# Router columns as weights, and the joints between the feed-forward stages rearranged, in a two-layer vision tower

## What was changed

In the routing the eight router columns become the stationary operand: one product gives 8 x 256 logits, ScalarE copies them, and TensorE turns them back. The counting of places takes operands typed F32R, and comes one step later. Fillers are put in at five places. The deviations of the first 16 tiles for the last stage are taken at the end of the feed-forward instead of at the start of the last stage, and waits for deviations move. In the last stage VectorE takes the first rows between two copies of weights.

```diff
@@ banded_attention, TensorE
             pipelined(pe, BATCH, body)
+            keep_warm(nc, ps[:, QB, :], ident, 3)
             pe.wait_ge(z["pc_ready"], 1)
...
             last.then_inc(z["yc_ps"], 1)
+            keep_warm(nc, ps[:, QB, :], ident, 2)
@@ routed_experts
+    lgT = sb("ex_lgT", [NE, 2, 2 * P])
-    sel = sb("ex_sel", [P, TILES, NE])
+    sel_r = sb("ex_sel", [P, TILES, NE], F32R)
+    sel = sel_r[:, :, :].bitcast(F32)
+    before_r = sb("ex_before_r", [P, P], F32R)
+    ones_r = sb("ex_ones_r", [P, P], F32R)
@@ ScalarE
+            def logits(u):
+                act.wait_ge(z["lt_ps"], u + 1)
+                if u >= 2:
+                    act.wait_ge(z["lg_ps"], u - 1)
+                cols = P if u == BATCH else 2 * P
+                cp(lgT[:, u % 2, 0:cols], ps[0:NE, LT, 0:cols], ACT.Copy).then_inc(z["lt_ready"], 1)
...
+                if u == 0:
+                    act.wait_ge(z["const_ready"], 1)
+                    cp(before_r[:, :], before[:, :], ACT.Copy).then_inc(z["rank_const"], 1)
+                    cp(ones_r[:, :], ones[:, :], ACT.Copy).then_inc(z["rank_const"], 1)
+                if u >= 1:
+                    logits(u - 1)
+            logits(BATCH)
@@ TensorE
             def gate(u):
                 pe.wait_ge(z["xs_ready"], u + 1)
+                cols = P if u == BATCH else 2 * P
+                for k in range(KC):
+                    last = mm(ps[0:NE, LT, 0:cols], w["wr"][:, k, :], xs[:, u % 2, k, 0:cols], start=(k == 0),
+                              stop=(k == KC - 1))
+                last.then_inc(z["lt_ps"], 1)
+
+            def turn_logits(u):
+                pe.wait_ge(z["lt_ready"], u + 1)
...
                 for t in range(1 if u == BATCH else 2):
-                    for k in range(KC):
-                        last = mm(ps[:, bank, (at + t) * NE:(at + t + 1) * NE], xs[:, u % 2, k, t * P:(t + 1) * P],
-                                  w["wr"][:, k, :], start=(k == 0), stop=(k == KC - 1))
+                    last = nc.tensor.transpose(ps[:, bank, (at + t) * NE:(at + t + 1) * NE],
+                                               lgT[:, u % 2, t * P:(t + 1) * P], ident[0:NE, 0:NE])
...
-                mm(..., before[:, :], sel[:, lo:hi, :]...)
+                mm(..., before_r[:, :], sel_r[:, lo:hi, :]...)
...
-                    last = mm(..., ones[:, :], bc(sel[:, t, :], 1, rest), ...)
+                    last = mm(..., ones_r[:, :], bc(sel_r[:, t, :], 1, rest), ...)
-            RANKED = (1, 2, 4, 6, 8)
+            RANKED = (2, 3, 5, 7)
             turn(0)
             for u in range(BATCH + 1):
                 if u < BATCH:
                     turn(u + 1)
+                if u >= 1:
+                    turn_logits(u - 1)
                 gate(u)
                 if u in RANKED:
                     ranks(RANKED.index(u))
+            turn_logits(BATCH)
+            ranks(len(RANKED))
@@ feed_forward, GpSimd
             for u in range(TILES - 3, TILES):
+                if u == TILES - 1:
+                    pool.wait_ge(z["xn_ready"], TILES)
+                    pool.wait_ge(z["summed"], TILES - 1)
+                    s.base, s.n = s.before + 3 * u + ROUNDED * parts_before(u), 0
+                    reciprocal_deviation(nc, pool, mem, s, (slice(0, CLS),))
+                    shift(nc, pool, mem, s, (slice(0, CLS),))
+                    s.before += s.n
                 body(u, u % 2)
@@ ScalarE
             centred(1, 1)
-            act.wait_ge(z["norm_ready"], 2)
             act.wait_ge(z["columns_in"], 16)
             turned(0, 0)
             turned(1, 1)
+            act.wait_ge(z["norm_ready"], 2)
@@ VectorE
+                if not more:
+                    finish(u - 1, 1 - p)
+                    s.wait()
+                    for t in range(CLS):
+                        nc.vector.bn_aggr(mem["mv"][:, t, :], mem["bn"][:, t, :]).then_inc(z["summed"], 1)
                 sums(u, p)
-                if not first:
+                if more and not first:
                     finish(u - 1, 1 - p)
...
-            aggregate(nc, mem)
+            aggregate(nc, mem, range(CLS, TILES))
@@ TensorE
+            keep_warm(nc, ps[:, YB, :], ident, 3)
             turn(0, 0)
             turn(1, 1)
             pe.wait_ge(z["f1_in"], 16)
+            keep_warm(nc, ps[:, YB, :], ident, 1)
             hidden(0, 0)
             pe.wait_ge(z["f2_in"], 16)
             pipelined(pe, TILES, body)
+            keep_warm(nc, ps[:, XB, :], ident, 5)
@@ quantised_ffn, GpSimd
-            for some in (slice(0, 2), slice(2, TILES)):
-                reciprocal_deviation(nc, pool, mem, s, (some,))
-                shift(nc, pool, mem, s, (some,))
-                pool.sem_inc(z["norm_ready"], 1)
+            reciprocal_deviation(nc, pool, mem, s, (slice(CLS, TILES),))
+            shift(nc, pool, mem, s, (slice(CLS, TILES),))
+            pool.sem_inc(z["norm_ready"], 1)
@@ ScalarE
-            act.wait_ge(z["norm_ready"], 1)
             centred(0, 0)
             centred(1, 1)
-            act.wait_ge(z["norm_ready"], 2)
...
             rows(0)
+            act.wait_ge(z["norm_ready"], 1)
             centred(2, 0)
@@ VectorE
-            for j in range(9):
-                if j % 2:
...
+            weights(1)
             rows(0, 0)
+            for j in (3, 5, 7):
+                weights(j)
             rows(1, 1)
@@ TensorE
             pe.wait_ge(z["wt_dve"], 4)
+            keep_warm(nc, ps[:, YB, :], ident, 2)
```

More of the change, by code:

```diff
@@ L1099, in routed_experts @@
     XB, GB, UB, TB, YB = 0, 2, 4, 6, 7
+    LT = 2
     x_rows, y_rows = d["x_rows"], d["y_rows"]
-    names = ("norm_ready", "pst", "vst", "fetched", "xn_ready", "x_ps", "xs_ready", "lg_ps", "const_ready", "d_ready",
+    names = ("norm_ready", "pst", "vst", "fetched", "xn_ready", "x_ps", "xs_ready", "lg_ps", "const_ready", "d_ready", "lt_ps", "lt_ready", "rank_const",
              "ex_ready", "sel_ready", "rank_ps", "rank_read", "placed", "owned", "scattered", "scattered_first", "xt_ps", "xt_ready", "g_ps", "u_ps",
@@ L1182, in _ @@
                 if u >= 2:
-                    act.wait_ge(z["lg_ps"], u - 1)
+                    act.wait_ge(z["lt_ps"], u - 1)
                 cols = BATCH if u == BATCH else 2 * P
@@ L1248, in choose @@
                     dve.wait_ge(z["const_ready"], 1)
-                s(tt(sel[:, lo:hi, :], lr[:, lo:hi, 0:NE], bc(valid[:, lo:hi], 2, NE), ALU.mult))
+                s(tt(sel_r[:, lo:hi, :], lr[:, lo:hi, 0:NE], bc(valid[:, lo:hi], 2, NE), ALU.mult))
                 s.wait()
@@ L1481, in ranks @@
                     pe.wait_ge(z["rank_read"], g)
-                mm(ps[:, RB, lo * NE:hi * NE], before[:, :], sel[:, lo:hi, :].rearrange("p t e -> p (t e)"),
+                else:
+                    pe.wait_ge(z["rank_const"], 2)
+                mm(ps[:, RB, lo * NE:hi * NE], before_r[:, :], sel_r[:, lo:hi, :].rearrange("p t e -> p (t e)"),
                    start=(g == 0), stop=False, skip_group_check=True)
@@ L1485, in ranks @@
                     rest = TILES - t
-                    last = mm(ps[:, RB, (t + 1) * NE:T1 * NE], ones[:, :], bc(sel[:, t, :], 1, rest),
+                    last = mm(ps[:, RB, (t + 1) * NE:T1 * NE], ones_r[:, :], bc(sel_r[:, t, :], 1, rest),
                               start=False, stop=(t == CLS), skip_group_check=True)
                 last.then_inc(z["rank_ps"], 1)
-            RANKED = (1, 2, 4, 6, 8)
+            RANKED = (2, 3, 5, 7)
             turn(0)
@@ L2773, in feed_forward @@
     names = ("norm_ready", "xn_ready", "x_ps", "xt_ready", "xb_ready", "hid_ps", "hid_ready", "y_ps", "ag_ready",
-             "dev_ready", "hb_ready", "h_done", "vst", "pst", "y_read", "fetched", "own_in", "columns_in", "f1_in", "f2_in", "w_scaled", "w_rounded", "dve_go", "pool_go")
+             "dev_ready", "hb_ready", "h_done", "vst", "pst", "y_read", "fetched", "own_in", "columns_in", "f1_in", "f2_in", "w_scaled", "w_rounded", "dve_go", "pool_go", "summed")
     z = {n: sem("ff_" + n) for n in names}
@@ L3213, in _, with weights @@
             s = Steps(dve, z["vst"])
-            for j in range(9):
-                if j % 2:
[L3216 to L3219, removed]
+            def weights(j):
+                dve.wait_ge(z["wt_ps"], j + 1)
+                for dst, src in turned_weights(j):
+                    last = nc.vector.tensor_copy(dst, src)
+                last.then_inc(z["wt_dve"], 1)
             def grid(src, t, m, top, sc, iv):
```

## The program it belongs to

```python
h = tokenizer(...); h = concat([cls_tok, h], axis=1)
h = h + attention0(layernorm(h))
# experts, on x = layernorm(h):
gate_logits = x @ Wr                        # (tokens, 8)
w, idx = top_k(gate_logits, 2); w = softmax(w)
y = (silu(x @ W1[e]) * (x @ W3[e])) @ W2[e] # for each token's two experts
h = h + sum of w * y
# second layer, on src = layernorm(h):
x = layernorm(src + fused_attention(src), ln1_g, ln1_b)
h = h + layernorm(x + relu(x @ ff1.T + b1) @ ff2.T + b2, ln2_g, ln2_b)
# last, on x = layernorm(h); q4 rounds blocks of 16 values to a 4-bit grid:
hid = silu(q4(x) @ q4(w_gate).T) * (q4(x) @ q4(w_up).T)
h = h + q4(hid) @ q4(w_down).T
```

## Baseline

| | us |
|---|---|
| median of 3 runs | 1193.42 (1188.72 to 1196.83) |
| the profiled execution's own time | 1197.31 |
| its span in the trace | 1195.5 |
| TensorE busy | 1020.3 (85%) |
| VectorE busy | 737.3 (62%) |
| GpSimd busy | 466.2 (39%) |
| ScalarE busy | 390.6 (33%) |

### Profiler output for the unedited kernel

One profiled execution on the slowest core, in us unless ns is written; L12 is line 12 of the kernel. 1 busy time (PEld: TensorE's weight loads), 2 busy tenths in 40 slices (PEclk: granted clock), 3 DMA queues, 4 the chain that ended last, 5 costly groups with the idle time before them and its releaser, 6 DMA issues. The chain is left out here.

```text
span 1195.5 us, 21508 instructions
## 1 busy us (share of the span) xinstructions
PE 1020.3 (85%) x6770; PEld 745.4 (62%) x6770; DVE 737.3 (62%) x1848; ACT 390.6 (33%) x945; POOL 466.2 (39%) x576
## 2 busy tenths in 40 slices
PE   0157888888999998898999999998779998689997
PEld 0155677577677765465666666665369997466665
DVE  7984666655422222686787678767506775587783
ACT  0151333212222224234445345343224442223221
POOL 4981100047100002633334224121036775388884
PEclk9977999956999999998999999998889999799998
DMA  9911800033211211553663563463040000000000
GB/s 315 343 38 59 294 0 0 1 98 132 70 60 58 63 62 42 114 119 65 130 130 82 113 127 88 79 127 101 21 170 1 0 0 0 1 9 9 18 18 19
DMA packets 66818, 94.92 MB, mean 79 GB/s; under 512 B 9273, under 2 KB 58889, under 8 KB 65329
## 3 DMA queue, kind: packets, MB, share of 16 engines
q1 hardware_dynamic: 63536, 85.48, 26.9%
q0 software_dynamic: 3200, 8.43, 2.1%
HBM read 53.28 MB, written 40.34 MB: 78 GB/s over the span
## 5 line engine op out<-in xcount | busy, mean ns | idle before, releaser
L1512 PE MATMUL ex_ps<-we_raw,ex_xT 128*128 x320 | 117.6, 491 | 0.0
L2072 ACT ACTIVATE fa_eT<-fa_ps 128x512 f32<-128x512 f32 x128 | 72.8, 591 | 65.9 <-PE fa_ps L2594 64.2
L2278 DVE TENSOR_REDUCE fa_nm<-fa_ps 128x2 f32<-128x514 f32 x128 | 82.9, 689 | 13.9 <-PE fa_ps L2530 13.8
L3387 PE MATMUL qf_ps<-qf_wg,qf_xT 128*128 128x352 f32 x272 | 88.7, 470 | 1.4 <-ACT qf_xT L3180 1.4
L458 PE MATMUL tk_ps<-tk_u,tk_qb 64*32 64x64 f32 x1024 | 24.9, 275 | 69.6 <-POOLq L325 56.8
L1426 DVE COPY ex_hT<-ex_ps 128x384 f32<-128x384 f32 x40 | 22.3, 558 | 92.6 <-PE ex_ps L1521 92.6
L2594 PE MATMUL fa_ps<-fa_qs,fa_ks 128*128 128x256 f32 x256 | 61.2, 333 | 11.9 <-ACT fa_eT L2072 10.3
L1512 PEld LDWEIGHTS ex_ps<-we_raw,ex_xT 128*128 128x128 f32 x320 | 55.4, 193 | 22.2 <-issue 1.2
L2970 PE MATMUL ff_ps<-ff_xT,wg_f 128*128 128x128 f32 x544 | 66.2, 283 | 3.2 <-ACT ff_xT L2869 3.2
L2970 PEld LDWEIGHTS ff_ps<-ff_xT,wg_f 128*128 128x128 f32 x544 | 66.0, 199 | 4.3 <-issue 3.5
L3387 PEld LDWEIGHTS qf_ps<-qf_wg,qf_xT 128*128 128x128 f32 x272 | 49.7, 192 | 29.5 <-issue 5.6
(11 more groups left out here) (511 smaller groups left out, 2405.4 us busy)
## 6 DMA issues: line engine op xcount, KB each, us to landing
x_rows<-tk_zero SPq DMA_DIRECT2D x8, 2176.0 KB, 17.4
we_raw<-in_L_ffn_W SPq DMA_DIRECT2D x24, 384.0 KB, 8.1
fa_qs<-fa_qk_rows SPq DMA_DIRECT2D x14, 514.0 KB, 8.4
fa_ks<-fa_qk_rows SPq DMA_DIRECT2D x28, 257.0 KB, 10.0
ex_xin<-x_rows SPq DMA_DIRECT2D x40, 128.0 KB, 2.1
y_rows<-ex_y SPq DMA_DIRECT2D x40, 128.0 KB, 1.7
fa_rsb<-fa_rs_rows SPq DMA_DIRECT2D x32, 132.0 KB, 2.8
fa_qk_rows<-fa_qhl SPq DMA_DIRECT2D x32, 128.5 KB
```

The source lines that it names most:

```text
L1512: last = mm(ps[:, bank + t % 2, 0:HD], xT[:, t % 2, k, :], raw[:, ds(e, 1), m, k * HD:(k + 1) * HD], start=(k == 0), stop=(k == KC - 1))
L2072: cp(eT[:, j % 8, :], ps[:, ST + j % 2, :], ACT.Exp).then_inc(z["e_ready"], 1)
L2278: nc.vector.tensor_reduce(nm[:, :, j], ps[:, b:b + 2, 0:TOK], AX.X, ALU.max, negate=True).then_inc(z["max_done"], 1)
L3387: last = mm(ps[:, GB + 2 * g + a, 0:HALF], xT[:, k, :], wg[:, g, k, a * HALF:(a + 1) * HALF], start=(k == 0), stop=(k == KC - 1))
```

## Forecast, written ahead of the run

TensorE was taken to bound the steady part of all four stages concerned, so only their joints could pay: 1193.4 - 5 (joint one) - 0.3 (joint two) - 1.1 - 5 (joint three) = 1182 us, range 1176 to 1190.

## On the chip

New time over old: 0.9908, so faster.

| | us |
|---|---|
| before, median of 14 runs | 1196.47 (1188.72 to 1200.50) |
| after, median of 14 runs | 1184.95 (1180.68 to 1187.92) |
| ratio after to before | 0.9908, 95% interval 0.9893 to 0.9924 |
| span of the profiled execution | 1195.5 before, 1183.9 after |

A forecast was written before the change was run, and what follows sets the result against it.

The forecast's parts named there:

- Joint one: Class rows of the first attention and the routing: terms summed to a gain of 5 us.
- joint two: Entry to the feed-forward: first two tiles finish earlier, the third waits for GpSimd; gain about 0.3 us.
- joint three: Entry to the last stage: 1.1 us from aggregations taken ahead and 5 us from earlier first quantised rows.
- the aggregations taken ahead: Entry to the last stage: sixteen of seventeen aggregations, 1.23 us together, go ahead of the last tile; gain 1.1 us.
- 5 us for the first rows: Last stage: ScalarE copies weights at once, not behind the 2.78 us power; first quantised rows ready about 5 us sooner.
- Fillers hold the clock through the class rows: First attention: if three fillers in the 3.16 us wait hold the clock, class-row products lose about 3.5 us.
- give 0.5 us back: End of the class rows: the two fillers there cost about 0.5 us of the gain.
- the experts start 1.2 us earlier: Routing: experts wait until sixteen scatters have landed; their start comes about 1.2 us earlier, part of about 2.8 us.
- a gap of 1.6 us between the scatters closes: Routing: a 1.6 us gap between the sixteen scatters closes; with the earlier start, about 2.8 us.
- The new gate costs 1.0 us at full clock: Routing: 256 columns streamed four times take 1.0 us at full clock, 1.9 at half, instead of 1.72.
- its way to the other side: 1196 us: fillers don't lift the clock, gates cost 1.9 us, late ranking delays scatters, end fillers delay the last stage.
- The first expert tile is slower after the longer idle time: Routed experts: the first tile runs slower after longer idling, giving about 1 us back.

## Looking back

### Why the prediction was right, and where its terms were off

The prediction was 1182 us for a median of 1193.4, a gain of 11.4; the measured medians of 14 runs each differ by 11.5 (1196.47 to 1184.95), ratio 0.9908. The absolute figure was 3 us too low, as the kernel before measured 3 us more over 14 runs than over the first three. The places were right: the profiled executions differ by 11.6 us, and 10.7 of them lie at the places named. That the total agrees so closely is in part luck: the first place gave 1.7 us less than forecast and the last 1.3 us more, and 0.9 us come from elsewhere. The places are called joints below. Joint one is the class rows of the first attention and the routing behind them, joint two the entry to the feed-forward, joint three the entry to the last stage. A turn is TensorE's transpose of a tile of rows ahead of its products.

The main cause of the outcome is joint three. From the end of the second attention to the third turn of rows in the last stage the changed kernel needs 7.4 us less. With only the two last stages changed the kernel took 1187.03 us against 1197.32, and the same stretch of its trace was shorter by 7.4 us. It is order of work, not fillers: with all new fillers left out the stage's third turn of rows came 0.57 us sooner still, and the kernel took 1187.07 us. Two parts of the new order were undone, each alone. With the deviations computed at the start of the last stage the kernel took 1188.66 us against 1195.85 (ratio 0.9945, where the whole change has 0.9908), and the stretch was 4.0 us longer than in the changed kernel. With VectorE's weight copies back ahead of the first rows the stretch was 3.0 us longer, but the code behind it ran 1.4 us faster, and the median (1185.28 us against 1195.85, ratio 0.9918) can't be told from the changed kernel's: this part is shown in a trace alone. In both, 1.5 to 1.7 us of the loss are the first tile's products at a lower clock, so the two figures aren't shares that add up.

- The last stage's entry: 1.1 us for the aggregations taken ahead, 5 us for the first rows. The stretch with the aggregations measured 1.14 us less and the way to the first gate product 5.08. The term that was missing is the clock: the first tile's products ran in 5.00 us instead of 6.17, another 1.2 us. The reason given for the 5 us was incomplete. It named ScalarE's weight copies, which stood behind the 2.78 us power. With those copies and VectorE's order changed but the power left at the stage's start, the first turn of rows came 10.15 us after the start, for 12.39 before and 7.58 in the changed kernel. So the early power brings the larger half, since GpSimd, busy with it, also rounds the first rows: it started on them at 1022.60 though VectorE had delivered at 1019.32, with its power and then the clearing of the semaphores of the stage before in between. What ScalarE's freed copies bring alone was not run.
- Fillers hold the clock through the class rows, 3.5 us, and give 0.5 us back: right in its mechanism. From the first class product to the end of the last one there were 8.68 us before and 5.10 after, 3.6 less. The end of the stage cost 0.84 us, where the fillers are still running when VectorE is done. With all fillers left out the class rows took 10.07 us to the routing's start, as before, for 7.33 with them. The granted clock was 0.50 in 238 to 246 before and 1.00 after. The Trainium skill ("TensorE: Matmul & The Clock Gate", section "What's actually happening") says that the default state is throttled and that activity releases it. The trace agrees for this stretch.
- In the routing, the experts start 1.2 us earlier and a gap of 1.6 us between the scatters closes, 2.8 us in all: this step failed. Counted from the routing's start, the first scatter came 0.7 us earlier (9.49 us for 10.19), the gap stayed (1.87 us, and 1.57 in the two other kernels that shared this routing and its fillers, for 1.63 before), and the experts' start came 0.5 us earlier (36.94 for 37.43). Counting places one step later put the third group's count behind a turn that waits for rows which VectorE makes only after its choice. With those rows made first the gap was gone, the sixteenth scatter came 1.24 us sooner and the kernel took 1183.60 us, a difference from 1184.95 that the intervals don't confirm.
- The new gate costs 1.0 us at full clock: it does (1.03), but so does the old gate (1.06 with the old routing under the fillers). Router columns as weights bought no gate time. With the old routing kept and the rest changed the kernel took 1181.58 us against 1197.32, ratio 0.9879, and its first expert tile was through 1.0 us sooner. The prediction ought to have seen this cost: it named the late count only in its way to the other side.
- The first expert tile is slower after the longer idle time, about 1 us back: not in the changed kernel (4.26 us for 4.32, behind a wait of 3.58 us for 0.47). It took 4.93 us with the gap closed, behind a wait of 5.28 us, but also 4.96 with the old routing under the fillers, behind 0.47 us. The idle time ahead doesn't decide it; what does stays open.
- The entry to the feed-forward, 0.3 us: less than 0.1. GpSimd's bias sum waits for loads that start with the stage, and comes 13.6 us behind their first in both kernels.

So joint one gave 3.3 us for 5 forecast (its terms add up to 4.8), joint three 7.4 for 6.1. In the stretch from the third turn of rows to the end another 1.1 us lie wholly in the very last projection: 5.78 us before, 4.66 after. The same product took 3.05 us in the kernel without fillers and in the one with VectorE's copies first, where the projection ahead of it took 4.64 and 4.60. The granted clock was 0.50 in 1187 to 1193 before, under the slow one, and 1.00 in 1180 to 1184 without fillers, under the fast one. What decides which of the last products are slow isn't shown. The Trainium skill ("TensorE: Matmul & The Clock Gate", section "What's actually happening") says that the count of slow products can differ from run to run of one kernel. One trace of each kernel is kept, so no run here shows it. I don't count this 1.1 us as won by the change.

Left open: why the two untouched stretches, up to the class rows and between the experts and the end of the second attention, differ by up to 4 us between profiled executions; what the parts of the new routing do one by one; and whether the last-stage fillers, 0.57 us in one trace, can be told in the medians.

### What to carry to other kernels

Look at the engine that the first tile of the next stage needs, each one in turn: work moved over the joint pays when it frees the engine that stands next in that tile's chain (GpSimd's rounding here), not just the one seen waiting. A filler pays where the clock was at half on a chain of TensorE work (3.6 us in the class rows here); where the clock is up already when the next rows are ready, it can stand in their way. When a step is pushed back in one engine's queue, check what it now stands behind: here a count of places waited for rows that another engine makes last.

### What the runs showed of the hardware

- The granted clock fell to half with only short waits ahead (1.29 us at the stage's start, 0.36 just before). With the old routing under the fillers it was 1.00 in 238 to 249, 0.64 in 249 to 250 and 0.50 in 256 to 266, and the engine was recorded busy 10.00 of 10 us in that last stretch, mostly with loads and 8-column gates (1.71 us for eight at half clock, 0.96 to 1.06 at full). A busy row isn't a full clock. With 256-column gates the clock stayed at 1.00 in 246 to 258 and fell behind waits of 1.33 and 0.35 us.
- The two routings also differ without fillers. The kernel before had a granted clock of 0.50 from 246 to 284, with TensorE recorded busy 32.4 of 38 us. With the new routing and no fillers it was 0.50 in 250 to 254, 1.00 in 256 to 262 and again in 266 to 275. The third turn of expert rows came no sooner for it (41.89 us after the stage's start for 41.75), since the experts wait for the scatters.
- Counting of places in F32R takes one instruction for each product where F32 takes two: for the first group one of 0.28 us and two that took 0.41 together, against two that took 0.40 together and four that took 1.14 together with the old operands. The clock fell within the latter, so the times compare only roughly.
- GpSimd's power costs by width: at the entry to the last stage 0.57 us for one column, 0.72 for two, 2.79 for fifteen, and 2.93 for sixteen at the feed-forward's end. In the routing of the kernel before one column took 0.80.
- Indirect scatters of 128 rows are issued 1.26 or 1.27 us apart on GpSimd in nearly all of each row of sixteen, in every kernel here; the second came 1.56 us behind the first.
